# First state's gate terms as a bias, the output's own part ahead of the last state, own rows picked in the attention, and another order within a group

**Trace summary.** How to read it: one execution, slowest core, us unless ns; L and a number is a source line. 1 busy time by engine, 2 the same in 40 slices (tenths; PEclk the granted TensorE clock), 3 DMA queues, 4 the chain that set the end, 5 groups by cost and what they waited for, 6 DMA issues and landing times. The chain is left out here.

```text
span 619.0 us, 10558 instructions; the slowest of 8 cores (611.2 to 619.0 us)
## 1 busy us (share of the span) xinstructions
PE 534.5 (86%) x3514; PEld 285.4 (46%) x3514; DVE 389.9 (63%) x985; ACT 454.9 (73%) x743; POOL 140.6 (23%) x175
## 2 busy tenths in 40 slices
PE   4687999999999999989999999984789988985866
PEld 2532333333343333333334345452478877874645
DVE  3413434436575447664665669954689999988565
ACT  2366999999988999989998832422388888885545
POOL 8000000000001000010000102911556656645334
PEclk9967999999999999999999999965699999998788
DMA  7999688878884889757782145000000000000000
GB/s 214 205 176 251 175 115 163 160 154 160 116 174 116 159 128 183 166 120 114 113 135 37 16 118 167 2 0 1 1 1 2 1 1 2 2 2 0 0 2 17
DMA packets 22263, 56.75 MB, mean 92 GB/s; under 512 B 6209, under 2 KB 8642, under 8 KB 21954
## 3 DMA queue, kind: packets, MB, share of 16 engines
q1 hardware_dynamic: 22178, 56.03, 45.6%
q10 hardware_dynamic: 32, 0.07, 0.1%
HBM read 34.84 MB, written 17.04 MB: 84 GB/s over the span
## 5 line engine op out<-in xcount | busy, mean ns | idle before, releaser
L497 ACT ACTIVATE att_probs<-att_slot 128x1024 f32<-128x1024 f32 (+2 forms) x320 | 276.1, 952 | 29.0 <-PE att_slot L405 27.7
L435 PE MATMUL att_sums<-att_probs,att_v_strips 128*32 128x512 f32 (+3 forms) x1536 | 162.4, 504 | 0.0
L405 PE MATMUL att_slot<-att_q_rows,att_k_rows 49*128 49x512 f32 (+3 forms) x768 | 134.4, 413 | 25.8 <-ACT att_probs L497 11.4
L405 PEld LDWEIGHTS att_slot<-att_q_rows,att_k_rows 49*128 49x128 f32 x768 | 64.8, 189 | 153.2 <-ACT att_probs L497 109.9
L605 DVE SCALAR_TENSOR_TENSOR att_probs<-att_probs,att_causal 128x256 f32<-128x256 f32 x192 | 96.0, 511 | 58.4 <-ACT att_probs L497 57.8
L120 POOL TENSOR_TENSOR rec_rstd<-rec_var_eps,rec_neg_half 128x8 f32<-128x8 f32 (+1 forms) x6 | 9.7, 1612 | 383.0 <-DVE rec_var_eps L113 383.0
L518 DVE SCALAR_TENSOR_TENSOR att_lo<-att_slot,att_hi 128x1024 fp32r<-128x1024 f32 x16 | 19.6, 1224 | 62.6 <-ACT att_hi L482 62.6
L435 PEld LDWEIGHTS att_sums<-att_probs,att_v_strips 128*32 128x32 f32 x1536 | 32.4, 109 | 54.9 <-issue 36.3
L579 DVE TENSOR_TENSOR y_strips<-att_sums,att_before 128x512 f32<-128x512 f32 x32 | 21.9, 688 | 37.1 <-PE att_sums L435 37.1
L1255 PE MATMUL mix_ring<-mix_c_xk,mix_from_ck 128*128 128x256 f32 x112 | 28.5, 398 | 6.6 <-DVE mix_c_xk L1564 6.6
L482 ACT ACTIVATE att_hi<-att_slot 128x1024 fp32r<-128x1024 f32 x16 | 16.4, 1025 | 22.2 <-PE att_slot L361 17.5
(11 more groups left out here) (228 smaller groups left out, 880.0 us busy)
## 6 DMA issues: line engine op xcount, KB each, us to landing
att_q_rows<-parts SPq DMA_DIRECT2D x96, 128.0 KB, 4.2
att_k_rows<-parts SPq DMA_DIRECT2D x96, 128.0 KB, 7.0
parts<-att_hi SPq DMA_DIRECT2D x16, 512.0 KB, 3.5
parts<-att_lo SPq DMA_DIRECT2D x16, 512.0 KB, 4.9
den<-in_xT SPq DMA_DIRECT2D x4, 512.0 KB, 8.0
rec_x_in_tok<-in_x SPq DMA_DIRECT2D x4, 512.0 KB, 6.3
num<-y_strips SPq DMA_DIRECT2D x63, 32.0 KB
den<-y_strips SPq DMA_DIRECT2D x63, 32.0 KB
```

The lines of the kernel that those rows point to most:

```text
L405: mm = nc.tensor.matmul(slot[:, to:to + queries.stop - queries.start], k_rows[gi % 2][rows, h, keys], q_rows[gi % 2][rows, h, queries], st ...
L435: mm = nc.tensor.matmul(sums[STRIP * h:STRIP * h + STRIP, from_:to], v_strips[:, j, HPG * gi + h, :], probs[i % RING][:, h, from_ - lo_:to ...
L497: nc.scalar.activation(probs_of(m), scores_of(g, m), ACT.Square).then_inc(squared, 1)
```

**Old kernel.**

| what | us |
|---|---|
| median of 3 runs (lowest, highest) | 624.96 (623.21, 640.69) |
| profiled execution: time, span of its slowest core | 620.83, 619.0 |
| TensorE busy | 534.5 (86%) |
| ScalarE busy | 454.9 (73%) |
| VectorE busy | 389.9 (63%) |
| GpSimd busy | 140.6 (23%) |
| ScalarE busy from 285 to 358.2 us (attention) | 66.51 of 73.20 |
| TensorE busy from 390 to 412 us (recurrence), at a granted clock of 0.90 | 17.86 of 22.00 |

**Reference program.**

```python
# 1: attention over 4 batches of 1024 tokens, 16 heads, second-order Taylor features
y = cumsum(k * v) . q / (sum(q * cumsum(k)) + 1e-12);   y = y @ Wo.T        # x1 = layernorm(x + y)
# 2: a gated recurrence whose steps are the 4 batches
c = in_c                                        # broadcast over the 1024 tokens
for xt in x1:                                   # 4 steps
    f, i = sigmoid(xt @ wf.T + c @ uf.T + bf), sigmoid(xt @ wi.T + c @ ui.T + bi)
    g = tanh(xt @ wc.T + c @ uc.T + bc)
    c = f * c + i * g
h = tanh(x1 @ wo.T + c @ uo.T + bo)             # x2 = layernorm(x1 + h)
# 3: four layers of time mix and channel mix;  4: a feed-forward step with sine waves
```

**Change tried.** Four things are done. The gate products with the first state, which is one column for all tokens, become three products of one column, added to the gates' bias. The output's bias and its product with the own rows run ahead of the wait for the last state; the bias is one product over a half of four tiles. The own rows of batches 0 and 1 are picked by VectorE inside attention, those of batch 2 at the start of the recurrence. Inside a group the order of TensorE's sums steps and of VectorE's work is another; the projection comes behind block 9 (before: 10), the output product behind block 1 (before: 4).

```diff
-        PARTS_AT, OUT_AT, TURN_AT = 10, 4, 18
+        PARTS_AT, OUT_AT, TURN_AT = 9, 1, 18
...
             def group(g):            # TensorE
                 at(g, score, 0)
+                at(g - 1, add_step, 5, 1)
+                at(g - 1, add_step, 6, 0)
                 at(g, score, 1)
+                at(g, score, 2)
+                at(g, score, 3)
                 at(g - 1, add_step, 6, 1)
-                at(g, score, 2)
-                at(g - 1, add_step, 7, 1)
-                at(g, score, 3)
-                at(g - 1, add_step, 6, 0)
                 at(g, score, 4)
                 at(g, score, 5)
+                at(g - 1, add_step, 7, 1)
...
                 at(g, score, 9)
+                at(g, score, 10)
                 at(g, add_step, 0, 1)
-                at(g, score, 10)
-                at(g, add_step, 1, 1)
                 at(g, score, 11)
                 at(g, add_step, 2, 0)
+                at(g, add_step, 1, 1)
                 at(g, score, 12)
+                at(g, score, 13)
                 at(g, add_step, 2, 1)
-                at(g, score, 13)
...
+            def own_step(g):         # VectorE, in attention
+                b = g // GROUPS - 2
+                if g % GROUPS == 0 and b >= 0:
+                    take_own(nc, dve, keep, b)
...
             def group(g):            # VectorE
+                at(g - 1, sums_out, 0)
+                at(g, norm_step, "sum")
                 at(g - 1, mask, 19)
-                at(g - 1, sums_out, 1)
                 at(g, mask, 0)
-                at(g - 1, sums_out, 0)
...
                 at(g, divide, 0)
+                at(g, own_step)
+                at(g, mask, 9)
                 at(g, split_low)
...
-                    nc.tensor.matmul(gate_ps[n][:, halves[a]], w_x[n][:, :], x1_T(b)[:, halves[a]], start=True, stop=False)
+                    mm = nc.tensor.matmul(gate_ps[n][:, halves[a]], w_x[n][:, :], x1_T(b)[:, halves[a]], start=True, stop=(b == 0))
...
+            def gates_from_first_state():
+                for n in range(NG):
+                    mm = nc.tensor.matmul(misc[:, n:n + 1], w_c[n][:, :], state0[:, 0:1], start=True, stop=True)
+                mm.then_inc(first_ready, 1)
+
+            def output_from_own(a):
+                nc.tensor.matmul(misc_tok[:, half_tiles[a], :], ones_row[:, :], out_bias[:, None, :].to_broadcast([1, HT, C]), start=True, stop=False)
+                for n in range(a * HT, (a + 1) * HT):
+                    nc.tensor.matmul(misc[:, cols(n)], own_T[:, cols(n)], w_out[:, :], start=False, stop=False)
+
+            def output_from_state(a):
                 pe.wait_ge(state_done, state_count(NB, a))
                 for n in range(a * HT, (a + 1) * HT):
-                    nc.tensor.matmul(misc[:, cols(n)], own_T[:, cols(n)], w_out[:, :], start=True, stop=False)
-                    nc.tensor.matmul(misc[:, cols(n)], ones_row[:, :], out_bias[:, :], start=False, stop=False)
-                    mm = nc.tensor.matmul(misc[:, cols(n)], state[:, cols(n)], u_out[:, :], start=False, stop=True)
+                    mm = nc.tensor.matmul(misc[:, cols(n)], state[:, cols(n)], u_out[:, :], start=False, stop=(n == (a + 1) * HT - 1))
...
+            dve.wait_ge(first_ready, 1)
+            nc.vector.tensor_tensor(first_bias[:, :], misc[:, 0:NG], gate_bias[:, :], ALU.add).then_inc(first_bias_done, 1)
+            take_own(nc, dve, keep, NB - 2)
...
-            take_own(1)
             next_state(2, 0)
-            take_own(2)
             next_state(2, 1)
-            take_own(LAST)
+            take_own(nc, dve, keep, LAST)
```

More of the change, by code:

```diff
@@ L53, in recurrence_constants @@
     keep["rec"] = {n: sb("rec_" + n, shape) for n, shape in shapes.items()}
-    for n in ("w_in", "att_out", "att_added", "moments_done", "rstd_done", "x1_done", "x1_turned", "x1_T_done"):
+    for n in ("w_in", "own_done", "att_out", "att_added", "moments_done", "rstd_done", "x1_done", "x1_turned", "x1_T_done"):
         keep["rec"][n] = sem(n)
@@ L127, in normalise_rows, with take_own @@
     return ins
+def take_own(nc, dve, keep, b):
+    rec = keep["rec"]
+    own, x1_own = rec["own"], keep["stream"]
+    x1 = batch_tiles(keep["den"], b)
+    dve.wait_ge(rec["x1_done"], b + 1)
+    if b == 0:
+        dve.wait_ge(rec["w_in"], len(REC_LOADS) * LOADED)
+        nc.vector.tensor_scalar(x1_own[:, :, :], x1, own[:, 0:1], None, ALU.mult).then_inc(rec["own_done"], 1)
+    else:
+        dve.wait_ge(rec["own_done"], b)
+        nc.vector.scalar_tensor_tensor(flat(x1_own[:, :, :]), flat(x1), own[:, b:b + 1], flat(x1_own[:, :, :]), ALU.mult,
+                                       ALU.add).then_inc(rec["own_done"], 1)
 def turn_x1(nc, pe, keep, b, out):
@@ L454, in group @@
                 at(g, score, 9)
+                at(g, score, 10)
                 at(g, add_step, 0, 1)
-                at(g, score, 10)
-                at(g, add_step, 1, 1)
                 at(g, score, 11)
                 at(g, add_step, 2, 0)
+                at(g, add_step, 1, 1)
                 at(g, score, 12)
+                at(g, score, 13)
                 at(g, add_step, 2, 1)
-                at(g, score, 13)
                 at(g, score, 14)
                 at(g, score, 15)
+                at(g, add_step, 3, 1)
                 at(g, score, 16)
-                at(g, add_step, 3, 1)
+                at(g, add_step, 4, 0)
                 at(g, score, 17)
-                at(g, add_step, 4, 1)
                 at(g, score, 18)
                 at(g, score, 19)
-                at(g, add_step, 4, 0)
-                at(g, add_step, 5, 1)
+                at(g, add_step, 4, 1)
             for g in range(N_GROUPS + 1):
@@ L628, in group @@
             def group(g):
+                at(g - 1, sums_out, 0)
+                at(g, norm_step, "sum")
                 at(g - 1, mask, 19)
-                at(g - 1, sums_out, 1)
                 at(g, mask, 0)
-                at(g - 1, sums_out, 0)
                 at(g, mask, 1)
                 at(g, mask, 4)
-                at(g, norm_step, "sum")
+                at(g, norm_step, "statistics")
                 at(g, mask, 5)
+                at(g, mask, 6)
+                at(g - 1, sums_out, 1)
+                at(g, norm_step, "moments")
                 at(g, divide, 0)
-                at(g, mask, 6)
-                at(g, norm_step, "statistics")
+                at(g, own_step)
+                at(g, mask, 9)
                 at(g, split_low)
+                at(g, mask, 10)
+                at(g - 1, next_values)
+                at(g, norm_step, "normalise")
+                at(g, mask, 13)
                 at(g, divide, 1)
[L642 to L646, removed]
+                at(g, mask, 14)
                 at(g, divide, 2)
-                at(g, mask, 14)
-                at(g, divide, 3)
                 at(g, mask, 15)
                 at(g, mask, 18)
-                at(g - 1, next_values)
+                at(g, divide, 3)
             for g in range(N_GROUPS + 1):
@@ L730, in recurrence @@
         w_x, w_c = ([rec[part + n] for n in GATES] for part in ("w_x_", "w_c_"))
+        NG = len(GATES)
         ones_row = sb("ones_row", [1, P])
@@ L734, in recurrence @@
         x1_T = lambda b: flat(batch_tiles(num, b))
-        x1_own, own_T = sb("x1_own", [P, NT, C]), sb("own_T", [C, T])
+        x1_own, own_T = keep["stream"], sb("own_T", [C, T])
+        first_bias = sb("first_bias", [C, NG])
         hidden, summed = sb("hidden", [P, NT, C]), sb("summed", [P, NT, C])
@@ L745, in recurrence @@
         last_divided, last_done = sem("last_divided"), sem("last_done")
-        own_done, own_turned, own_T_done = sem("own_done"), sem("own_turned"), sem("own_T_done")
+        own_turned, own_T_done = sem("own_turned"), sem("own_T_done")
+        first_ready, first_bias_done = sem("first_ready"), sem("first_bias_done")
         gates_ready, gates_done = sem("gates_ready"), sem("gates_done")
@@ L751, in recurrence @@
         LAST = NB - 1
-        NG = len(GATES)
         QUARTERS = 4
@@ L759, in recurrence @@
         gate_count = lambda b, a, n: NG * (HALVES * b + a) + n + 1
-        state_count = lambda b, a: 1 if b == 0 else HALVES * b + a
+        state_count = lambda b, a: HALVES * b + a - 1
         block = ctx.enter_context(nc.Block())
@@ L776, in gates_from_x @@
                         pe.wait_ge(gates_done, gate_count(b - 1, a, n))
-                    nc.tensor.matmul(gate_ps[n][:, halves[a]], w_x[n][:, :], x1_T(b)[:, halves[a]], start=True, stop=False)
+                    mm = nc.tensor.matmul(gate_ps[n][:, halves[a]], w_x[n][:, :], x1_T(b)[:, halves[a]], start=True, stop=(b == 0))
+                    if b == 0:
+                        mm.then_inc(gates_ready, 1)
             def gates_from_state(b, a):
@@ L785, in turn_own @@
             def turn_own():
-                pe.wait_ge(own_done, NB)
+                pe.wait_ge(rec["own_done"], NB)
```

(32 more changed lines are left out.)

**Predicted.** ScalarE was taken to pace attention, and TensorE's wait and output passes the recurrence's end. The second tanh 12 us earlier and 4 us net in attention take about 624 to 608 us, range 600 to 615.

**After the run.** New time over old: 0.9613, so faster.

| | before | after |
|---|---|---|
| median, us | 624.09 | 599.33 |
| after / before, 95% interval | | 0.9613 (0.9584 to 0.9642) |
| profiled execution, span of its slowest core, us | 620.83, 619.0 | 599.56, 597.7 |
| attention: first square to last transposed copy, mean of 8 cores | 317.2 | 304.7 |
| from that copy to the output's second tanh | 68.0 | 56.6 |

The change saves 24.8 us. Medians are of all executions; ratios leave out executions in which cores of one die ran at a lower granted clock and took over 1% longer. The two profiled executions are 21.3 us apart (620.83 and 599.56), and the mean over their cores 21.9 us: 12.5 us less in attention and 10.2 us less between attention and mixing, against 0.6 us more at the start and 0.2 us more from mixing on.

The account below looks back on a forecast made before the run.

Parts of the forecast that it names:

- the two places: Attention: projection one block earlier, output product three; 0.4 us in each of eleven groups and 1 us in three less.
- ScalarE sets the pace: Attention: ScalarE is the pacing engine, idle 0.52, 0.34 and about 0.2 us in projection groups, 1.57 us at the output product.
- The loss that the prediction named: Attention: a block now waits for a sums step behind the projection, losing part of the gain; 4 us net.
- the second tanh 12 us earlier: End of the recurrence: the second tanh was to come at about 410 instead of 422.82, 12 us less.
- First state as a bias: Recurrence: the first state's twelve gate passes lie mostly in the shadow of sums' transfer and divisions; 1 to 2 us.
- Output: Behind the last state: only sixteen passes, about 2 us, instead of bias, own part and state in some 15.3 us.
- Own rows picked in attention: VectorE's chain ahead of the last state: picks of 1.27 and 2.05 us move into attention, where VectorE has slack.
- Bias and own part ahead of the state: End of the recurrence: these products, about 3.7 us, go into TensorE's 3.04 us wait for the last state.
- the clock would stay up: End of the recurrence: filling the wait should keep TensorE busy and its clock up; no separate size given.

**Why the prediction was right in direction and wrong in size.**

The forecast was 608 us from about 624, with 600 to 615 as the range. The kernel takes 599.33 us, 0.67 below the range. The gain is 24.8 us where 16 were forecast: 12 from the recurrence and 4 from attention.

**The cause of the outcome.** It is in two parts of about the same size. With the whole order of before put back into attention's groups, and all else as changed, the kernel took 612.77 us (ratio 0.980): that is the recurrence's part, and it comes mostly from the output behind the last state. The new order takes the kernel from there to 599.33 us (ratio 0.9613): attention fell from 317.2 to 304.7 us, because TensorE's sums steps, VectorE's list and the places of the projection and of the output product (the two places, below) now fit one another, so that ScalarE's squares follow almost without a gap. That the order as a whole carries this is shown; how much each of its parts carries is not.

**Attention, the step that failed.** The prediction put the gain on the two places, the projection one block earlier and the output product three, at 0.4 us in eleven groups and 1 us in three, less some loss: 4 us. It measured 12.5 us, and the reason was another one. Groups with a projection gained 0.76 us each, those with the output product 1.47 us (21.75 to 20.28, from high part to high part), and the stretch behind it, with the transposition, 2.06 us (21.50 to 19.44); the first groups, which wait for transfers, lost 1.9 us. The two places alone, in the old order, made attention 17 us longer (334.0 us) though the gap ahead of the high part shrank as forecast, from 0.52 to 0.24 us. Of the combinations that were run, all on top of the changed recurrence, only the whole set gains:

| TensorE's order | VectorE's list | places | group with projection, us | plain group, us | attention, us | kernel / before |
|---|---|---|---|---|---|---|
| old | old | old | 19.27 | 17.34 | 317.4 | 0.980 |
| old | old, one step moved | new | 19.50 | 17.35 | 334.0 | 1.006 |
| new | old, one step moved | new | 20.05, some 21.6 | 18.20 | 329.8 | 1.003 |
| new | new | old | 20.70 or 23.4 | 16.6 | 343.4 | 1.026 |
| new | new | new | 18.51 | 16.6 | 304.7 | 0.961 |

Part of what the three mixtures lose is clock: in each of them the granted clock fell to 0.50 for a while within some of attention's groups on most or all cores, which it did in neither the whole old set nor the whole new one once the first 70 us were over. In the mixture with the old places, groups with a projection took 20.70 us at the full clock and 23.4 us where it fell.

The prediction read the idle brackets in ScalarE's timeline, said that ScalarE sets the pace, and asked which of the brackets a moved job would close. Two things were left out. TensorE stood as well, 7.0 us for squares from 76 to 280 us, and was busy for 193.95 of these 204 us, ScalarE for 186.21: both engines were nearly full and each handed its delay on to the other; after the change TensorE's waits for squares are gone. And plain groups, to which the prediction gave nothing, gained some 0.7 us each (17.34 to 16.6), because the squares run closer and the idle time of 0.23 us between two groups is gone. The Trainium skill, Perfetto Trace Analysis, Optimization Strategy, says that the same gap repeating on the engine that should be full can mean too few buffers in SBUF or PSUM. Here the gaps of 0.22, 0.52 and 0.34 us repeated in every group with a projection; with the same three slots and four buffers two gaps of 0.24 and 0.51 us are left, and the group is 0.76 us shorter: another order of giving them free was enough for that.

The loss that the prediction named, a block that waits for a sums step behind the projection, did appear: 0.51 us in each group with a projection.

**The recurrence.** Forecast was the second tanh 12 us earlier; it came 11.3 us earlier (68.0 to 56.6 us behind attention's last copy), and mixing began 10.2 us earlier. All of it is the output: TensorE's wait of 3.04 us for the last state is gone, and from the first output pass to the second tanh it is 6.4 us on average, where it was 14.9; the gate products ahead of it ended 0.3 us later than before. The parts that the prediction listed (13.3 us of output behind the state, 3.3 us of picks, 1 to 2 us for the first state) add up to more than its 12 us, and it does not say which of them it took as covered. Two of them gave nothing, so that the sum came close is partly luck. Sizes by part:

- First state as a bias: 1 to 2 us forecast, nothing gained in the changed kernel. With the order of before in attention, the last gate products ended 48.3 us behind attention's last copy, against 50.0 us before the change: 1.7 us. In the changed kernel they ended at 50.3 us. There TensorE, without the twelve gate passes, stood 2.51 to 2.69 us for the division on six cores, and the granted clock fell to 0.50 behind it. With the output's bias and own part behind the last state, two cores had such a wait (2.57 and 2.62 us) and kept the clock; their gate products ended 2.0 us earlier than on three cores where it fell.
- Output: before, it took up to 15.4 us at 1.2 GHz; after, 6.17 us at 2.4 GHz on seven of eight cores and 7.80 us on the one where the clock fell within it. In a run with the bias wide, but the own rows picked in the recurrence and the own part behind the state, it took 11.49 us on a core where the clock was at 0.50 throughout. Estimated from that core, the clock gives some 5.3 us and the new form of the products the other 3.8 us.
- Own rows picked in attention: the prediction took 3.3 us off VectorE's chain for it. This step failed. With the own rows picked in the recurrence again the kernel took 600.37 us (ratio 0.9615): the last state came 2.0 us later, and the passes that run ahead of it cover that.
- Bias and own part ahead of the state: with these behind the state again, half by half, the kernel took 603.66 us (0.9595 to 0.9725), and mixing began no later on six cores, one of which lost its clock (65.9 against 66.2 us behind the copy). The changed kernel gives 1.2 us back here: it runs both halves of the own part before both halves of the state, so that the two tanhs are 0.89 us apart instead of 3.03, and mixing begins 9.6 instead of 8.4 us behind the second. With the own rows picked in the recurrence and the passes behind the state, the clock fell in the output on six cores of eight, and mixing began 3.8 us later. So either one alone is nearly enough, while the prediction named both as gains.

That the clock would stay up was right for the output on seven of eight cores; between attention and the output it now falls once on every core, which it did not before. That it stays up because TensorE is kept busy is not shown: in the run with picks and passes both put back it also stayed up after a wait of 2.46 us, and with the bias and own part run twice it fell on one core with no wait at all.

**What to carry to other kernels.**

Where two engines are both nearly full and linked by a few slots in each direction, an order is one thing: take the lists of all engines and the places of the side jobs as a set, and do not judge one by itself, since three mixtures of the old order and the new were 2.3 to 4.7% slower here than the old order (ratios 1.003, 1.006 and 1.026 against its 0.980), while the whole new order was 1.9% faster. Read the waits of both engines, not the idle brackets of one; a gap that gets shorter says little while the group's period does not. Two remedies for the same wait are not added up. And work that is taken away in one place can open a wait in another: here twelve gate passes went, TensorE stood 2.5 us for a division instead, and the gate products ended no earlier (50.3 against 50.0 us).

**What the runs showed of the hardware that was not expected.**

In these runs the granted clock does not follow from the length of a wait alone. With the own rows picked in the recurrence and the output's bias and own part behind the last state, waits of 2.46 and 2.51 us on two cores ended in the full clock on one and in half of it on the other. With only the bias and own part behind the state, core 1 fell to half after a wait of 1.74 us, while cores 2 and 7 kept the full clock after 1.75 us. With bias and own part run twice, core 0 fell to 0.50 although TensorE was busy for all of the 2.00 us ahead. In the changed kernel core 3 fell within the output although TensorE was busy from 391.5 to 395.0 us without a gap. What decides it stays open.

A small operation of VectorE can stand until GpSimd's large one beside it ends. With the own rows picked in the recurrence again, on core 3:

```profile
388.20 4.59 POOL L991 TENSOR_TENSOR mix_from_ck<-mix_from_ck,mix_from_vectors 128x2048 f32<-128x2048 f32 x1
...
389.24 3.57 DVE L708 TENSOR_SCALAR ff_from_turns<-ff_from_vectors 128x4 f32<-128x4 f32 x1
```

The operation on four columns took 3.57 us, until 392.81 us, while GpSimd's ended at 392.79 us; the like operations behind it took 0.17 us. In the changed kernel, on four of eight cores, the pick of the last batch met the same GpSimd operation and took 4.62 us instead of 2.06. The Trainium skill, SBUF — State Buffer, Who interferes with whom, says that VectorE and GpSimd share a pair of SBUF ports under an exclusive lock, held for a whole instruction. This trace agrees: the two end within 0.02 us of each other.
